# A state-space scan whose B rows are spread over the partitions by fp32 products instead of bf16 products of a three-part split

**Profile.** The page is one execution under the profiler, slowest core; times in us unless marked ns, Lnnn a source line. Parts: engine busy times, 40 slices in busy tenths (PEclk is TensorE's granted clock), DMA queues, the critical chain, the costliest instruction groups (busy, mean ns, idle before and its releaser), DMA issues. The chain is left out here.

```text
span 574.2 us, 8078 instructions; the slowest of 8 cores (567.9 to 574.2 us)
## 1 busy us (share of the span) xinstructions
PE 493.8 (86%) x2560; PEld 332.6 (58%) x2560; DVE 377.2 (66%) x1014; ACT 342.4 (60%) x789; POOL 198.0 (34%) x184
## 2 busy tenths in 40 slices
PE   5699898988899999778988877899699776998897
PEld 1266675666455775446554655666467433565585
DVE  0767667775242666888868755373799798996454
ACT  1378866887575665497769774545565734544222
POOL 0255322352000000335334421234269523884443
PEclk8999999999999999999999989899899985999999
DMA  8840000000224452080000003244165020732553
GB/s 183 253 162 0 2 1 1 1 2 1 65 83 124 146 156 83 7 293 1 2 1 0 2 2 78 75 116 112 51 154 133 27 75 18 163 99 54 124 137 91
DMA packets 32024, 44.22 MB, mean 77 GB/s; under 512 B 3120, under 2 KB 28688, under 8 KB 31728
## 3 DMA queue, kind: packets, MB, share of 16 engines
q1 hardware_dynamic: 31408, 42.78, 26.7%
q10 hardware_dynamic: 576, 0.95, 0.9%
HBM read 37.92 MB, written 5.80 MB: 76 GB/s over the span
## 5 line engine op out<-in xcount | busy, mean ns | idle before, releaser
L572 POOL TENSOR_TENSOR work<-work 128x512 f32<-128x512 f32 x54 | 68.1, 1268 | 87.8 <-DVE work L634 58.5
L556 ACT ACTIVATE work<-psum 128x512 f32<-128x512 f32 (+1 forms) x68 | 39.2, 582 | 65.1 <-PE psum L528 60.5
L1547 POOL TENSOR_TENSOR work<-work 128x384 f32<-128x384 f32 (+1 forms) x48 | 42.8, 898 | 94.3 <-DVE work L1540 94.1
L528 PE MATMUL psum<-work,w_up 128*128 128x256 f32 x256 | 70.0, 399 | 3.8 <-DVE work L634 2.7
L536 PE MATMUL psum<-work,w_down 128*128 128x256 f32 x256 | 68.7, 393 | 3.2 <-POOL work L572 3.0
L634 DVE SCALAR_TENSOR_TENSOR work<-work,psum 128x512 f32<-128x512 f32 (+1 forms) x68 | 44.9, 667 | 30.3 <-ACT work L556 29.6
L528 PEld LDWEIGHTS psum<-work,w_up 128*128 128x128 f32 x256 | 49.7, 199 | 20.5 <-issue 7.7
L1389 POOL TENSOR_TENSOR work<-work 128x512 f32<-128x512 f32 x16 | 21.2, 1328 | 109.7 <-DVE work L1343 109.7
L536 PEld LDWEIGHTS psum<-work,w_down 128*128 128x128 f32 x256 | 48.3, 194 | 15.9 <-POOL work L572 8.0
L1300 PE MATMUL psum<-wqkv,xn 128*128 128x512 f32 x96 | 49.9, 615 | 6.5 <-DVE work L1343 4.7
L1489 ACT ACTIVATE work<-work 128x192 f32<-128x192 f32 (+1 forms) x128 | 49.5, 421 | 1.5 <-DVE work L1510 1.3
(11 more groups left out here) (205 smaller groups left out, 1012.9 us busy)
## 6 DMA issues: line engine op xcount, KB each, us to landing
work<-expert_weight_rows SPq DMA_DIRECT2D x64, 256.0 KB, 4.3
position_scores<-w_up SPq DMA_DIRECT2D x16, 320.0 KB, 2.3
work<-position_scores SPq DMA_DIRECT2D x32, 128.0 KB, 2.8
w_up<-in_up_weights SPq DMA_DIRECT2D x1, 2048.0 KB, 10.0
w_down<-in_down_weights SPq DMA_DIRECT2D x1, 2048.0 KB, 14.4
mix<-in_mix_weights SPq DMA_DIRECT2D x2, 789.0 KB, 10.2
qk<-state_readout_rows SPq DMA_DIRECT2D x2, 512.0 KB, 4.7
spare<-state_readout_rows SPq DMA_DIRECT2D x2, 512.0 KB, 5.0
```

The source lines that it names most:

```text
L528: ins = nc.tensor.matmul(up[:, n * SEQ:(n + 1) * SEQ], b.w_up[:, pair * 128:(pair + 1) * 128], self.xn, start=True, stop=True)
L556: nc.scalar.activation(part(self.tanh_h[p % self.TURNS]), part(self.ups[p % self.TURNS]), ACT.Tanh, scale=0.5).then_inc(self.tanh, 1)
L572: return queue.tensor_tensor(h, h, self.weights[load % 2][:, p % self.PER_LOAD], ALU.mult)
L1547: pool.tensor_tensor(probs, probs, self.sums_of(i, m).unsqueeze(2).broadcast_to([128, len(heads), n]), ALU.mult).then_inc(self.normalised, 1)
```

**Starting point.**

| what | us |
|---|---|
| median of 3 executions (577.99 to 579.34) | 578.26 |
| profiled execution, its own time | 576.25 |
| profiled execution, span of its slowest core | 574.2 |
| PE busy (matmul) | 493.8 (86%) |
| DVE busy | 377.2 (66%) |
| ACT busy | 342.4 (60%) |
| POOL busy | 198.0 (34%) |
| L724, the spread products, x32 records, busy | 6.8 |
| L729, the sum over states, x64 records, busy | 34.1 |
| L865, the drive, x32, busy | 22.2 |
| L872, the scan, x32, busy | 38.9 |

**Reference program.**

```python
x_conv = silu(conv(x_z) + conv_b)
Bm = x_conv @ B_w + B_b                      # 16 states
Cm = x_conv @ C_w + C_b
dt = softplus(x_conv @ dt_w + dt_b)          # 256 channels
dA = exp(dt[..., None] * A[None, None])
dB = dt[..., None] * Bm[..., None, :]
h = dA_t * h + dB_t * x_t[..., None]         # scan over the tokens
y_t = sum(h * C_t[:, None, :], axis=-1)
```

**Modification.** The bias addition writes the rows of B and C into an area of their own, 256 fp32 columns. The steps that made three bf16 parts are gone, and so are the parts. The spread is an fp32 product with 32 contraction rows, from those rows. `Ln` no longer waits for the rows to be split and stored, since they do not lie in `u` any more. The store of the C rows waits for the bias addition, as before.

```diff
-        self.parts = carve(SEQ, BF16)
+        self.bc = carve(SEQ)
...
-        self.bc, self.rest = self.u[:, 0], self.u[:, 1]
-        self.high, self.mid = (self.conv[:, 0, n * 128:(n + 1) * 128].bitcast(BF16) for n in range(2))
...
             if j == 0:
-                pe.wait_ge(self.split_ready, 1)
+                pe.wait_ge(self.rows_ready, 1)
                 pe.wait_ge(self.dt_in, 1)
...
                 for n in range(2):
-                    ins = nc.tensor.matmul(self.sides[n], b.fold32_bf[0:96, j + n:j + n + 1].broadcast_to([96, 128]), self.parts[0:96], start=True, stop=True)
+                    ins = nc.tensor.matmul(self.sides[n], b.fold32[0:32, j + n:j + n + 1].broadcast_to([32, 128]), self.bc[0:32], start=True, stop=True)
                 ins.then_inc(self.spread_b, 1)
...
             act.wait_ge(self.plus_one, 1)
-            act.wait_ge(self.split_ready, 1)
-            act.wait_ge(self.c_stored, 16)
             nc.scalar.activation(self.u, self.w, ACT.Ln).then_inc(self.logged, 1)
...
         if k == 5:
-            sp.wait_ge(self.split_steps, 1)
+            sp.wait_ge(self.rows_ready, 1)
             sp.dma_start(self.c_rows, self.bc[STATES:2 * STATES]).then_inc(self.c_stored, 16)
...
-            bc, rest, high, mid, parts = self.bc, self.rest, self.high, self.mid, self.parts
-            split = Chain(dve, self.split_steps)
             dve.wait_ge(self.mixed, 2)
-            s = slice(0, 2 * STATES)
-            split.link(v.tensor_scalar(bc[s], self.sides[0][s], vec(b, ("bc_b", 0), 2 * STATES), None, ALU.add))
-            split.link(v.tensor_copy(high[s], bc[s]))
-            split.link(v.tensor_tensor(rest[s], bc[s], high[s], ALU.subtract))
-            split.link(v.tensor_copy(mid[s], rest[s]))
-            v.tensor_copy(parts[0:32], high[s])
-            v.tensor_copy(parts[32:64], mid[s])
-            v.tensor_tensor(parts[64:96], rest[s], mid[s], ALU.subtract).then_inc(self.split_ready, 1)
+            rows = slice(0, 2 * STATES)
+            v.tensor_scalar(self.bc[rows], self.sides[0][rows], vec(b, ("bc_b", 0), 2 * STATES), None, ALU.add).then_inc(self.rows_ready, 1)
```

More of the change, by code:

```diff
@@ L664, in __init__ @@
             sem("dt_input_ready"), sem("softplus_exp"), sem("softplus_sum"), sem("softplus_log"))
-        self.act_steps, self.dt_ready, self.u_ready, self.split_steps, self.split_ready = (
-            sem("scalar_steps"), sem("dt_ready"), sem("u_ready"), sem("split_steps"), sem("split_ready"))
+        self.act_steps, self.dt_ready, self.u_ready, self.rows_ready = (
+            sem("scalar_steps"), sem("dt_ready"), sem("u_ready"), sem("bc_rows_ready"))
         self.c_stored = sem("c_rows_stored")
```

**Estimate beforehand.** TensorE was taken as the full engine where most spreads lie; longer fp32 pairs add 3.2, 2.6 and about 0.7 us, so 578.26 + 6.5 gives 584.8 us, range 581.0 to 588.0 us.

**After the run.** The kernel now needs 1.7% more time.

The changed kernel takes 589.33 us (median of four, 588.14 to 590.62), the kernel before 578.8 us (median of four on the same chip). The medians lie 10.5 us apart, where 6.5 us were forecast and the range ended at 588.0 us. The ratio on record is 1.0166, 95% interval 1.0132 to 1.0201, which stands for 7.6 to 11.6 us. All medians and ratios here leave out the executions in which the cores of one die show a lower granted clock than the others and take some per cent longer.

What follows compares the result with a forecast made beforehand.

Steps and rivals of the forecast that it cites:

- the two stretches: 423.7 to 451 us and 488.7 to 516 us before the change: TensorE busy 26.69 and 26.68 of 27.30 us.
- I take the 32 contraction rows to cost as much as 128, so a pair costs 0.64 us more.: Spread products on TensorE: a bf16 pair takes 0.22 us, an fp32 pair 0.86 us, whatever the contraction rows.
- First stretch, 3.2 us.: 423.7 to 451 us: about five pairs, all on the chain, at 0.64 us each, add 3.2 us.
- Second stretch, 2.6 us: 488.7 to 516 us: about five pairs add 3.2 us, less 0.6 us as the chain runs over VectorE.
- 0.7 us for the pair at the lower clock: One pair just before 488.7 us, where the granted clock is lower, adds about 0.7 us.
- slack of 0.6 us against VectorE: TensorE's idle time in 488.7 to 516 us, 0.6 of 27.3 us, taken off the added time there.
- the sum of 6.5 us: Whole kernel: added time of 3.2, 2.6 and about 0.7 us, with nothing counted for what was removed.
- Pairs ahead of and between the stretches find idle TensorE and cost nothing.: Spread pairs outside 423.7 to 451 and 488.7 to 516 us: TensorE has idle time for them, nothing added.
- Nothing was counted for what was removed: Both scans' preludes: six VectorE steps per scan and ScalarE's wait before Ln go, but other waits hold the chain; no gain.
- the 1.5 us by which the prediction let VectorE's softplus step move up: First scan's prelude: Exp ends at 413.48 us, the softplus step starts at 414.97 us, so it can start 1.5 us earlier.

**Why the prediction was right in direction and wrong in size.**

The direction and the place were right, the size was not: 10.5 us between the medians (ratio 1.0166, interval 1.0132 to 1.0201) against a forecast of 6.5 us and a range that ended at 588.0 us; the kernel took 589.33 us.

In this section a pair is the two spread products that TensorE does for two states; there are 16, pair 1 to 8 in the first scan and 9 to 16 in the second. Norm 1 and 2 open the first and the second scan, norm 3 and 4 the last experts of each sequence. Stages between them are means of the eight cores of a profiled execution.

**The main cause.** TensorE is full where most pairs lie, and a pair became 1.02 us longer, not 0.64: from pair to pair the kernel before has 5.40 us and the changed one 6.42 us. 0.64 us are the passes of fp32 (0.43 us for a product of 256 columns, where bf16 takes 0.11); 0.38 us come from the change of form, from products of 128 rows to 32 and back. At each of the two changes the weights of the next product are loaded only 0.31 us after the start of the record ahead, and not right at its start as between products of one form, which costs about 0.09 us before the new form and 0.10 us in its first fp32 record. With the same fp32 products over 96 rows (64 of them zero) the loads lay beside the product ahead again, the kernel took 584.4 us and the pair-to-pair time was 6.04 us; the kernel before took 579.1 us beside it. So about 5 of the 10.5 us are passes and about 5 are what the form adds on top of them.

**TensorE is full in the two stretches (about five pairs up to norm 2, and the last five pairs).** Right: 31.88 of 32.00 us and 31.97 of 31.97 us are busy afterwards, and the chain of waits runs over TensorE in both; in the second it ran over VectorE before.

**"I take the 32 contraction rows to cost as much as 128, so a pair costs 0.64 us more."** This is the step that failed. For the passes it held to the hundredth. What it left out is what a narrow product does to its neighbours, 0.38 us a pair. The trace before held the hint: the bf16 product stood in it as `96*128` and followed its neighbours without a gap, and the shared expert's products of 64 rows or columns already had starts 0.1 us late. In the kernel before, from the projection to the product of form `128*64` it is 0.95 us, where others have 0.86 or 0.87:

```profile
389.70 1.03 PE L528 MATMUL psum<-work,w_up 128*128 128x256 f32 x4
390.57 1.03 PE L536 MATMUL psum<-work,w_down 128*128 128x256 f32 x4
391.52 0.65 PE L531 MATMUL psum<-work,ws_up 128*64 128x256 f32 x2
```

The rule of the Trainium skill, in "TensorEngine Tiling (Array Packing)", section Key Properties, that a change of tiling mode drains TensorE, would have put the question. The trace agrees: with 32-row spreads a change of form costs about 0.19 us between fp32 products.

**First stretch, 3.2 us.** Measured 4.1 us from norm 1 to norm 2. Four pairs lie between pair 3 and norm 2 (3.7 us), and up to pair 3 the kernel lost 0.4 us net. With the passes alone (fp32 over 96 rows) the stage grew by 2.5 us, less than the 3.2.

**Second stretch, 2.6 us and 0.7 us for the pair at the lower clock, with a slack of 0.6 us against VectorE.** Measured 5.5 us from norm 3 to norm 4; with the passes alone 2.0 us. The form alone (bf16, 32 rows) left this stage at 50.57 us, against 50.54 before, yet on top of the passes it added 3.5 us. The slack of TensorE against VectorE is used once. Between pair 12 and pair 16 lie four pairs: by the pair-to-pair times the form alone should add 1.2 us there and added 0.1, the passes alone 2.6 and added 1.5, both together 4.1 and added 3.1. So about 1.0 us is hidden in each of the three kernels, where the prediction had 0.6. Of the 3.5 us, 1.4 us lie between pair 11 and pair 12 (5.62 to 6.99 us), where TensorE still runs at the lower of its two clocks (0.50, which is 1.2 GHz). Windows of 3 us, the first of them 3 us behind the start of the same product (L514), show that (before, core 1, then after, core 6; the clock is the third number from the end):

```profile
485.67:488.67 3.00, 3.00 (x7) 1.70 (x7) 2.62 (x4) 2.69 (x5) 1.83 (x2) 0.50 0.51 114
488.67:491.67 3.00, 3.00 (x9) 1.62 (x8) 2.79 (x3) 1.69 (x4) 1.63 (x2) 0.75 1.11 219
491.67:494.67 3.00, 2.99 (x11) 1.70 (x10) 2.76 (x4) 2.44 (x6) 2.62 (x3) 1.00 0.77 192
```

```profile
493.56:496.56 3.00, 3.00 (x6) 1.66 (x6) 1.98 (x4) 2.69 (x5) 1.82 (x2) 0.50 0.30 64
496.56:499.56 3.00, 3.00 (x7) 1.96 (x6) 2.86 (x4) 1.68 (x4) 1.25 (x2) 0.50 1.07 245
499.56:502.56 3.00, 3.00 (x7) 1.10 (x7) 0.84 (x2) 1.39 (x3) 2.47 (x3) 0.68 0.78 221
```

The granted clock of 1.00 came 7.5 us behind the start of L514 on the slowest core before, and 10.9 us behind it on the slowest core after (4.2 to 7.5 us and 7.8 to 11.1 us over the eight cores). TensorE was busy throughout in both, and a pair at 0.50 takes 2.00 us in the chain. Why the clock rose later was not tested.

**The parts that cancelled.** For the passes alone, which is what the sum of 6.5 us counted, the stages from norm 1 to norm 4 grew by 4.1 us and the median by 5.3. So the sum put them 1 to 2 us too high, and that hid a part of what the form added: the miss of 4 us is smaller than the step left out, which is luck.

**Pairs ahead of and between the stretches find idle TensorE and cost nothing.** Right in sum between them (norm 2 to norm 3: 22.01 and 22.18 us), but not for the reason given. Norm 2 to pair 8 grew by 1.1 us; pair 8 to pair 9 gave 0.9 us back (13.98 to 13.11 us). Of this 0.6 us is the dt projection of the second scan, 2.74 us before and 2.17 us after in the mean of the cores; on the slowest core of each it is 3.24 us (core 1, before) and 1.97 us (core 6, after). Windows over this part on these cores, before, then after:

```profile
453.00:466.70 13.70, 11.46 (x34) 6.08 (x33) 11.80 (x23) 7.36 (x13) 4.13 (x4) 0.88 0.00 1
```

```profile
462.00:475.50 13.50, 11.60 (x36) 5.71 (x35) 10.40 (x18) 7.40 (x13) 3.99 (x4) 1.00 0.01 2
```

On core 6 of the changed kernel the clock did not fall there. Ahead of the projection TensorE was idle for 1.20 us, before it was 2.23 us, and the projection ran at full clock in seven cores of eight; before, in two of eight. With fp32 over 96 rows it was the same (pair 8 to 9: 12.97 us), with bf16 over 32 rows it was not (14.1 us, as before).

**Nothing was counted for what was removed (six small VectorE steps per scan, and two waits of ScalarE ahead of Ln).** Close. Without the split pair 1 comes 1.8 us earlier (norm 1 to pair 1: 16.63 to 14.84 us), more than the 1.5 us by which the prediction let VectorE's softplus step move up. By pair 3 it is gone: norm 1 to pair 3 is 29.13 us before and 29.56 us after. Pair 1 to pair 3 became 2.2 us longer, and 1.7 us even with bf16 spreads over 32 rows: GpSimd waits there for the C rows, which a DMA stores and brings back. In the chain of the kernel after:

```profile
417.73 1.44 DMA state_readout_rows<-work
419.18 4.16 DMA qk<-state_readout_rows
423.38 1.26 POOL work L572
```

That the two waits of Ln were worth nothing that can be measured is shown by the kernel that takes them away alone: 579.33 us beside 579.1, with a ratio of 0.9998 (0.9969 to 1.0026). What the split itself was worth was not run alone; in the bf16 kernel with 32 rows, whose pair 1 is 2.1 us early, norm 1 to pair 3 is 28.76 us, 0.4 us under before.

**What to carry to other kernels.**

A narrow product on a full TensorE is not priced by its columns and passes alone. Read the form in its record, and look at the start of its weight load: a load that starts with its product and not beside the one ahead, though nothing else is waited for, was here the mark of a change of form. Going to 32 rows and back to 128 cost 0.38 us here with two fp32 products in between and 0.29 us with two bf16 ones. Compare with padding by zero rows: padding to 96 rows made the products no longer and took the changes away. And price two costs in the same stretch together: each alone may be hidden by the same slack.

**What the runs showed of the hardware that had not been expected.**

- A narrow product makes the product behind it slower: in the changed kernel the weights of the first sum are loaded only at its own start, its first record takes 0.53 us instead of 0.43, and so the start behind the sums is 0.1 us late. The sum over states has 666 ns a record there, 633 ns before and 626 ns with the 96-row product.
- More TensorE work ahead of the dt projection of the second scan went with a higher granted clock through it (1.00 on the slowest core, before 0.88): the projection took 1.97 us in seven of eight cores, where before the cores took 1.97 to 3.51 us. Nothing was run to tell cause from company here.
- Between the norms of the last two units every core of the kernel before took 50.53 or 50.54 us, although the granted clock rose 4.2 to 7.5 us behind the same product. The chain ran over VectorE there; in the changed kernel, where it runs over TensorE, the cores spread from 55.03 to 56.61 us.
